# Filler products on TensorE, expert choice dealt out between blocks two groups later, and three row buffers in the two routing stages of a two-layer graph network

### Which function is being tuned?

```python
xn = _layernorm(x)
x = x + gat(xn, edges) + mix(xn)                    # layer 0: attention over edges, then segment sums
xn = _layernorm(x)
gate = xn @ L0_ffn_Wg + L0_ffn_bg                   # routing 0: the two best of 8 experts for each row
x = x + sum over the two experts of (gelu(xn @ W1[e] + b1[e]) @ W2[e] + b2[e])
xn = _layernorm(x)
x = x + relu(gcn(relu(gcn(xn, W1)), W2)) + mix1(xn) # layer 1: two graph convolutions
xn = _layernorm(x)
probs = softmax(xn @ L1_ffn_gate_w + L1_ffn_gate_b) # routing 1: the best expert, with a capacity
x = x + probs_best * expert(xn)                     # rows past the capacity get nothing
```

### Which lines change?

In both routing stages `choose` and `place` become generators: each `yield` is a point at which VectorE's program takes up its next block. They handle group g-2 instead of g-1, in steps between the blocks of group g. `disp` holds three groups. TensorE's `rank` comes in the middle of a group, and ahead of each group's first transposition TensorE gets six products whose results are never read (`keep_warm`). In routing 1 ScalarE makes the normalised rows, `scale` takes a group in one instruction, and the weights are loaded in the stage before. In normalise_edges the 52 transposes come ahead of the folding of weights, and every other copy back goes to ScalarE. In edge_steps three VectorE instructions take the place of four of GpSimd.

```diff
+def keep_warm(nc, out, still, moving, n):
+    for _ in range(n):
+        nc.tensor.matmul(out, still, moving, start=True, stop=True)
 # edge_steps
-                nc.gpsimd.tensor_scalar(inside[:, :, :], fl[:, :, :], 0.0, float(P - 1), ALU.max, ALU.min).then_inc(told, 1)
-                nc.gpsimd.tensor_tensor(runs[:, :, :], fl[:, :, :], inside[:, :, :], ALU.subtract).then_inc(told, 1)
-                nc.gpsimd.tensor_scalar(runs[:, :, :], runs[:, :, :], 8192.0, None, ALU.mult).then_inc(told, 1)
-                nc.gpsimd.tensor_tensor(runs[:, :, :], runs[:, :, :], fd[:, :, :], ALU.add).then_inc(told, 1)
+                nc.vector.tensor_scalar(outside[:, :, :], fl[:, :, :], 0.0, float(P - 1), ALU.max, ALU.min).then_inc(told, 1)
+                nc.vector.tensor_tensor(outside[:, :, :], fl[:, :, :], outside[:, :, :], ALU.not_equal).then_inc(told, 1)
+                nc.vector.scalar_tensor_tensor(runs[:, :, :], outside[:, :, :], 16384.0, fd[:, :, :], ALU.mult, ALU.add).then_inc(told, 1)
 # normalise_edges, TensorE: the loop of 52 transposes moved up to here
+                keep_warm(nc, fold[3][:, 0:D], m.ident[:, :], m.gram[:, 0, 0:D], 4)
+                for q in range(NQ4):
+                    ...
                 pe.wait_ge(s["weights"], 16 * 9)
 # normalise_edges, the copies back: VectorE the even ones, ScalarE the odd ones
-                for q in range(NQ4):
+                for q in range(0, NQ4, 2):
+                for q in range(1, NQ4, 2):
+                    act.wait_ge(s["unturned"], q + 1)
+                    nc.scalar.copy(...).then_inc(s["copied"], 1)
 # both routing stages, VectorE (routing 1 takes 3 steps at a time while i < CHOSEN = 3)
-                for g in range(NGR + 1):
+                for g in range(NGR + 2):
+                    first = choose(g - 2) if g >= 2 else iter(())
+                    second = place(g - 2) if g >= 2 else iter(())
+                    for i in range(G):
+                        if g < NGR:
+                            finish(G * g + i)
+                            if i > 0:
+                                stats(G * g + i - 1)
+                        for _ in range(4):
+                            next(first if i < CHOSEN else second, None)
+                        if i == CHOSEN - 1:
+                            for _ in first:
+                                pass
+                    for _ in second:
+                        pass
                     if g < NGR:
-                        for k in range(G * g, G * g + G):
-                            finish(k)
-                            if k > G * g:
-                                stats(k - 1)
                         stats(G * g + G - 1)
                         variance(g)
-                    if g >= 1:
-                        choose(g - 1)
-                    if g < NGR:
                         normalise(g)
-                    if g >= 1:
-                        place(g - 1)
 # both routing stages, TensorE
                 def turn_normal(k):
-                    pe.wait_ge(s["xn_ready"], k + 1)
                     if k >= 2:
                         pe.wait_ge(s["xt_ready"], k - 1)
+                    if k % G == 0:
+                        keep_warm(nc, bank[4 + k % 2][:, 0:D], m.ident[:, :], m.m0[:, 0, :], 6)
+                    pe.wait_ge(s["xn_ready"], k + 1)
...
+                        if g >= 2 and k % G == CHOSEN - 1:
+                            rank(g - 2)
-                    if g >= 1:
+                    if 1 <= g <= NGR:
                         gate(G * g - 1)
-                        pe.wait_ge(s["counted"], g)
...
 # both: three buffers of rows
-                        dve.wait_ge(sent[g % 2], 32 * G * (g // 2))
+                        dve.wait_ge(sent[g % DG], 32 * G * (g // DG))
 # routing 1, VectorE scales a group at once, ScalarE normalises
-                    V.tensor_scalar(us[:, k % 4, 0:MH], m.agg[:, k, :], m.dinv[:, k:k + 1], None, ALU.mult).then_inc(s["u_ready"], 1)
+                    V.tensor_tensor(us[:, g % 2, :, 0:MH], m.agg[:, part, :], m.dinv[:, part].unsqueeze(2).to_broadcast([P, G, MH]),
+                                    ALU.mult).then_inc(s["u_ready"], 1)
+                def normal(g):
+                    act.wait_ge(s["shifted"], g + 1)
+                    ...
+                        nc.scalar.activation(disp[g % DG][:, i, 0:D], rows_of(k), ACT.Identity, bias=shift[:, k:k + 1],
+                                             scale=m.rstd[:, k:k + 1]).then_inc(s["xn_ready"], 1)
 # routing 1: its weights are loaded during the second convolution
-                sp.dma_start(w2[0:MH, :], a["L1_gnn_W2"]).then_inc(s["weights"], 16)
+                    sp.dma_start(m.last_w2[0:MH, :], a["L1_gnn_W2"]).then_inc(s["later"], 16)
```

More of the change, by code:

```diff
@@ L895, in normalise_edges @@
         blank = sb("blank", [P, 1, RW])
-        s = {n: m.sem("ne_" + n) for n in "blank blanked logw turned back cols rowps rows colps exps exped unturned done chain".split()}
+        s = {n: m.sem("ne_" + n) for n in "blank blanked logw turned back cols rowps rows colps exps exped unturned done copied chain".split()}
         wfct, wq, wkt, wvt = (sb(n, [P, KC, D]) for n in ("wfct", "wq", "wkt", "wvt"))
@@ L1051, in _ @@
                     nc.scalar.activation(al[:, o], al[:, o], ACT.Exp).then_inc(s["exped"], 1)
+                for q in range(1, NQ4, 2):
+                    act.wait_ge(s["unturned"], q + 1)
+                    nc.scalar.copy(exv[:, :, 4 * q:4 * q + 4, :].rearrange("p c j h -> p j c h"),
+                                   bank[q % 4][:, :].rearrange("p (j c h) -> p j c h", j=4, h=H)).then_inc(s["copied"], 1)
             @block.tensor
             def _(pe):
+                keep_warm(nc, fold[3][:, 0:D], m.ident[:, :], m.gram[:, 0, 0:D], 4)
+                for q in range(NQ4):
+                    pe.wait_ge(s["logw"], min(4, (16 * q + 15) // CS + 1))
+                    if q >= 4:
+                        pe.wait_ge(s["back"], q - 3)
+                    for i in range(4):
+                        last = nc.tensor.transpose(bank[q % 4][:, i * P:(i + 1) * P], top[:, (4 * q + i) * P:(4 * q + i + 1) * P], m.ident[:, :])
+                    last.then_inc(s["turned"], 1)
                 pe.wait_ge(s["weights"], 16 * 9)
@@ L1089, in fold_out @@
                     last.then_inc(s["m0_made"], 1)
[L1091 to L1097, removed]
                 fold_out()
@@ L1353, in _ @@
                             nc.gpsimd.indirect_dma_start(m.buf0_d, bass.IndirectOffsetOnAxis(ap=m.slots[:, e, k:k + 1], axis=0),
[L1354 to L1357, removed]
+                                                         disp[:, g % DG, i, :], None, bounds_check=m.buf0_d.shape[0] - 1,
+                                                         oob_is_err=False).then_inc(sent[g % DG], 16)
+                for u in range(DG):
+                    pool.wait_ge(sent[u], 32 * G * ((NGR + DG - 1 - u) // DG))
             @block.vector
@@ L1566, in gate @@
                     pe.wait_ge(s["xt_ready"], k + 1)
-                    if i == 0 and g >= 2:
-                        pe.wait_ge(s["g_back"], g - 1)
+                    if i == 0 and g >= 1:
+                        pe.wait_ge(s["g_back"], g)
                     for q in range(KC):
@@ L1572, in gate, with rank @@
                     last.then_inc(s["g_made"], 1)
+                def rank(g):
+                    pe.wait_ge(s["counted"], g + 1)
+                    if g >= 2:
+                        pe.wait_ge(s["slots"], g - 1)
+                    flat = both[:, :, :].rearrange("p b e -> p (b e)")
+                    nc.tensor.matmul(ranks(g), tri[:, :], flat, start=True, stop=True)
+                    nc.tensor.matmul(totals(g), m.ones[:, :], flat, start=True, stop=True).then_inc(s["totals"], 1)
                 mix(0)
@@ L1966, in _ @@
                 pipeline(sp, NB, 1, (0, load))
+                if which == 1:
+                    sp.wait_ge(s["later"], 64)
                 if which == 0:
@@ L2236, in finish_and_route1 @@
         bank = [ctx.enter_context(nc.psum_tensor(f"fr_bank{i}", [P, 512], F32)) for i in range(8)]
-        s = {n: m.sem("fr_" + n) for n in ("weights masks ones u_ready ut_made ut_ready made res_ready stat chain var std xn_ready "
-                                           "xt_made xt_ready g_made g_back l_in exped counted totals t_ready p_ready r_ready slots "
-                                           "sent0 sent1 experts res_out").split()}
-        sent = [s["sent0"], s["sent1"]]
+        s = {n: m.sem("fr_" + n) for n in ("masks ones u_ready ut_made ut_ready made res_ready stat chain var std xn_ready "
+                                           "xt_made xt_ready g_made g_back l_in exped counted totals t_ready p_ready r_ready slots shifted "
+                                           "sent0 sent1 sent2 experts res_out").split()}
+        sent = [s["sent0"], s["sent1"], s["sent2"]]
```

(98 more changed lines are left out.)

134 lines of the change are left out of this document (83 added, 51 removed).

### Where does the old version spend its time?

One profiled execution on the slowest core, in us unless ns is written; L12 is line 12 of the kernel. 1 busy time (PEld: TensorE's weight loads), 2 busy tenths in 40 slices (PEclk: granted clock), 3 DMA queues, 4 the chain that ended last, 5 costly groups with the idle time before them and its releaser, 6 DMA issues. The chain is left out here.

```text
span 5242.9 us, 62004 instructions
## 1 busy us (share of the span) xinstructions
PE 3541.3 (68%) x13904; PEld 2780.2 (53%) x13905; DVE 2519.1 (48%) x6004; ACT 1048.0 (20%) x2215; POOL 3048.6 (58%) x2898
## 2 busy tenths in 40 slices
PE   3956666666499976998655555554455555577998
PEld 3734344443377765887544444444444444465665
DVE  5467887777613553222644434444333333363434
ACT  0122222221299911332100000000000000042111
POOL 2077777776399934322377777776777777722111
PEclk9976766776699987999565666665555555567999
DMA  4398778777688863222411111112111111132221
GB/s 106 107 245 245 240 241 243 243 242 228 200 272 273 253 211 105 67 71 87 138 33 32 33 32 33 34 31 46 32 32 33 33 33 33 29 117 90 73 79 34
DMA packets 437413, 617.01 MB, mean 118 GB/s; under 512 B 104714, under 2 KB 315466, under 8 KB 437003
## 3 DMA queue, kind: packets, MB, share of 16 engines
q1 hardware_dynamic: 306767, 391.02, 23.5%
q0 software_dynamic: 107728, 200.97, 15.6%
q10 hardware_dynamic: 22812, 23.86, 1.8%
HBM read 418.38 MB, written 211.62 MB: 120 GB/s over the span
## 5 line engine op out<-in xcount | busy, mean ns | idle before, releaser
L1928 POOL DMA_INDIRECT big<-t_d,src_tiles x1564 | 1492.5, 954 | 622.2 <-issue 454.0
L2151 PE MATMUL v_bank<-big,v_oh 128*128 x3328 | 687.6, 393 | 921.0 <-POOLq L1924 862.3
L2151 PEld LDWEIGHTS v_bank<-big,v_oh 128*128 128x128 f32 x3328 | 654.3, 301 | 996.9 <-issue 996.9
L735 POOL DMA_INDIRECT big<-xl_d,src_steps x832 | 788.9, 948 | 264.7 <-issue 227.3
L875 PE MATMUL se_z_ps<-big,se_oht 128*128 x1664 | 696.5, 575 | 361.2 <-DVE se_z L775 314.2
L2006 DVE TENSOR_TENSOR big<-big,v_bank 128x64 f32 x1664 | 367.1, 221 | 1143.6 <-PE v_bank L2151 920.2
L875 PEld LDWEIGHTS se_z_ps<-big,se_oht 128*128 128x128 f32 x1664 | 430.0, 279 | 627.3 <-issue 547.2
L1176 POOL TENSOR_TENSOR ae_v<-ae_v,ex 128x2048 f32<-128x2048 f32 x104 | 380.6, 3674 | 92.4 <-DMA ae_v<-xj_d 91.4
L775 DVE TENSOR_TENSOR se_z<-se_z_ps,big 128x528 f32<-128x528 f32 x416 | 292.2, 702 | 256.5 <-DMA big<-xl_d,src_steps 248.3
L1218 PE MATMUL ae_sums<-ae_v,ae_oh 128*128 128x266 f32 x1664 | 393.8, 394 | 25.8 <-ACT ae_oh L1167 21.6
L1218 PEld LDWEIGHTS ae_sums<-ae_v,ae_oh 128*128 128x128 f32 x1664 | 309.0, 191 | 110.6 <-issue 58.5
(11 more groups left out here) (495 smaller groups left out, 4938.1 us busy)
## 6 DMA issues: line engine op xcount, KB each, us to landing
xj_d<-big SPq DMA_DIRECT2D x208, 528.0 KB, 3.4
ae_v<-xj_d SPq DMA_DIRECT2D x208, 528.0 KB
se_dlb<-dlr_d SPq DMA_DIRECT2D x104, 256.0 KB, 5.1
big<-t_d,src_tiles POOLq DMA_INDIRECT x1564
buf_d<-ne_blank SPq DMA_DIRECT2D x4, 4112.0 KB
e_xs<-buf_d SPq DMA_DIRECT2D x56, 258.0 KB, 2.9
big<-xl_d,src_steps POOLq DMA_INDIRECT x832
cp_y<-y_d SPq DMA_DIRECT2D x14, 896.0 KB, 7.4
```

Source lines behind the costliest of these rows:

```text
L735: nc.gpsimd.indirect_dma_start(half_of(u)[:, k, :], None, table, bass.IndirectOffsetOnAxis(ap=m.src[:, t:t + 1], axis=0)).then_inc(landed[ ...
L1928: nc.gpsimd.indirect_dma_start(rows[:, t % RING, :], None, table, bass.IndirectOffsetOnAxis(ap=m.srct[:, t:t + 1], axis=0)).then_inc(lande ...
L2151: last = nc.tensor.matmul(bank[u][:, k * MH:(k + 1) * MH], oh[:, u, k, :], of_block(rows, at[k]), start=True, stop=True)
```

### What were the times without the change?

| what | value |
|---|---|
| median of 3 runs | 5233.2 us |
| the profiled execution: its own time | 5244.6 us |
| the profiled execution: its span in the trace | 5242.9 us |
| TensorE busy, share of the span | 68% |
| GpSimd busy | 58% |
| VectorE busy | 48% |
| mean granted TensorE clock | 0.735 |
| 1950 to 2000 us (in routing 0): TensorE, VectorE busy; granted clock | 34.81, 27.21 us; 0.74 |
| 4650 to 4700 us (in routing 1): TensorE, VectorE busy; granted clock | 37.44, 33.57 us; 0.64 |

### Did it help?

Faster: a run takes 1.7% less time than it did.

The changed kernel takes 5145.28 us, the median of four runs (5144.1 to 5154.3), beside 5234.92 us for the kernel before: a ratio of 0.9829, with a 95% interval of 0.9812 to 0.9846. It is 89.6 us faster.

A forecast was written before the change was run, and what follows sets the result against it. It took the order at a group's border to bound routing 0, with GpSimd bounding it after the change. Terms of 30 + 36 + 17 + 4 = 87 us gave 5146 us; it predicted 5148 us, range 5112 to 5188 us.

The forecast's parts named there:

- 30 us in routing 0: Routing 0: choosing and placing leave the group border, GpSimd's sends then bound the stage; 30 us saved.
- 36 us in routing 1: Routing 1: about 5.5 us for each of seven groups, less 4 us for delay, plus 2 us for weights.
- 17 us in normalise_edges: normalise_edges: VectorE's long scans begin some 15 us sooner, and shared copies give 2 us more.
- 4 us in edge_steps: edge_steps: GpSimd's work that goes lay at the stage's end, worth about 4 us.
- the idle time per group: Routing 0: GpSimd idles 7.62 us per group; without waits six periods would give back 46 us.
- the further 8 us kept back for waits and contention: Routing 0: some waits and contention of transfers stay, beside GpSimd's later first group; 30 us taken, not 46 us.
- its main step: Routing 1: border waits of 1.81 and 2.46 us lie behind choosing and placing, half clock follows; about 5.5 us a group.
- the 4 us kept back for the extra group of delay: Routing 1: handling groups one group later costs 4 us, taken off the stage's gain.
- the weights loaded ahead: Routing 1: weights that are there already save 2 us.
- The strongest way to the other side: Routing stages: clock stays at half, six products lie on 14 groups' path, 86 us; 5290 us; slower had chance 0.02.
- the earlier transposes: normalise_edges: without the folding ahead of the transposes, VectorE's long scans begin some 15 us sooner.
- the copies shared with ScalarE: normalise_edges: sharing the copies back gives 2 us more.

### Why was the prediction right in its sum, and where its steps missed?

Predicted were 5148 us, from 30 us in routing 0, 36 us in routing 1, 17 us in normalise_edges and 4 us in edge_steps (these sum to 87 us, that is, to 5146 us). Measured were 5145.3 us, with 30.6, 37.1, 14.1 and 3.9 us in the traces, 85.7 us in all. The main cause of the 89.6 us is that the groups of the two routing stages follow one another faster. These stages give 67.7 us, 3.1 us of it ahead of routing 1's first product, and they owe it to different parts of the change.

**Routing 0: the bound was right, the terms offset each other.** The prediction held that TensorE waited at each group's border for choosing and placing, that GpSimd's 14 sends of about 1.27 us would bound a group once that was gone, and that this gives 30 us. GpSimd's 98 sends do stand back to back for 127 us in the changed kernel, where they took 163 us before. But the idle time per group had been read off one border, 7.62 us, and made 46 us; there were gaps at five of the six borders, and they sum to 38.7 us. The first send came 5.3 us later in the stage, not 8 us. Of the further 8 us kept back for waits and contention 3 us came: each send grew from 0.976 to 0.991 us and its issue gap a little, so that the stretch from the first send to the last fell by 35.7 us. The filler plays no part in this stage's time: without the filler products routing 0 took 175.3 us, with them 176.3 us, and the filler added to the kernel before gave 1.7 us, which is no more than the scatter of this stage, although it raised the granted clock there from 0.77 to 0.85. What a half clock would cost in the new order was not measured, since the clock was 0.89 even without the filler. What paid is the new order, in which choosing and placing are done two groups later, away from the border, together with the third buffer that it needs.

**Routing 1: the sum was right, its main step missed what carries it.** The prediction put the whole gain down to the two waits at a border that lie behind choosing and placing: "the half clock follows them too ... I expect gaps to remain: about 5.5 us for each of seven groups". The filler had no term of its own. The period did fall by 5.3 us, for six periods, 32.0 us; the 4 us kept back for the extra group of delay did not occur (ahead of the first group's scores the stage is 2.7 us shorter, behind the last group's 0.7 us longer), and the weights loaded ahead gave 3.1 us, not 2 us. But removing the waits does not by itself bring the full clock. Measured apart, everything in the change but the filler shortens this stage by 1.5 us (172.8 to 171.3 us), which is within the scatter, the filler alone by 12.6 us (to 160.2 us), and both together by 34.0 us (to 138.8 us). With the new order TensorE does the same products, but without filler it rests 1.61 us at the border until the first normalised row block is there, and behind that rest the 128x256 product takes 1.06 us and not 0.60 us for 16 us of a 20.5 us group; the granted clock is 0.56 over these groups, that is, mostly at 1.2 GHz. With six filler products in the rest it is 0.97, nearly always at 2.4 GHz. The filler alone raised it to 0.87 and yet gave only a third of the gain, since TensorE then waited for VectorE, 4.38 us at one border, which still had choosing, normalising and placing to do there. Order and clock need one another here: the gains apart sum to 14.1 us and together they are 34.0 us. One thing is not separated: "everything but the filler" holds the move of normalising to ScalarE, for which TensorE rests at the border, and the new order with VectorE normalising and without filler was not run, so the order by itself may be worth more than 1.5 us. The Trainium skill, "TensorE: Matmul & The Clock Gate", section "HAM oscillation — how this bites in real kernels", describes such a loop, in which a wait in each round sends the array back to the slow clock so that every round starts cold. This trace agrees as to the loop, half clock behind each of the six borders without filler, but the waits in the Trainium skill's case last some 3 to 5 us, and here 1.61 us did it.

**The strongest way to the other side did not occur.** It was that the filler would run at half clock on the path, 1.0 us a product. Six products took 2.75 us, 0.46 us each. That is longer than the 1.61 us rest of routing 1 that they fill, so some 1 us a group is on the path (an estimate, the difference of the two), and the higher clock more than pays for it.

**A loss inside the gain.** The prediction noted that ScalarE gets more to do and put no price on it. The price is 7.7 us in one run: with normalising left on VectorE routing 1 took 131.1 us instead of 138.8 us. Seven row blocks take 3.55 us on ScalarE and 2.35 us on VectorE, and the copies of transposed blocks that TensorE's gate products wait for stand behind them: 9.1 us of waits, beside 0.5 us with VectorE normalising. Part of the price is the clock, 0.90 beside 0.95 over the stage's products; the two parts are not separated. The Trainium skill, "ScalarE: Activation LUTs", section "Rules for kernel authors", advises VectorE for plain additions and multiplications; the runs agree, 0.59 us against 0.41 us for one row block by itself.

**The third buffer is a condition of the new order.** The prediction did not speak of it. With two buffers and all else as changed the kernel took 5286.6 us, more than before the change: placing two groups later brings the sends of group g-2 right ahead of the normalising of group g, which then waited 16.7 us in each of five groups of routing 0. Whether it is also a gain by itself is open. In the kernel before, VectorE already waited for those sends, 11.5 us over five groups of routing 0, so a third buffer in the old order might give up to about that much of the 30.6 us (an estimate from that wait); it was not run.

**normalise_edges and edge_steps.** The prediction gave 15 us to the earlier transposes and 2 us to the copies shared with ScalarE. Putting only the transposes back cost 15.2 us; the shared copies gave nothing that can be seen, and this 2 us term is the one that failed. Behind the exponentials TensorE's 52 transposes ran at a median of 0.421 us, against 0.306 us before, and VectorE and ScalarE waited for them between copies, so TensorE and not the copying paced the end of the stage. In edge_steps GpSimd's last four instructions ended the stage before, and it ends 3.9 us sooner; no run put them back, and in the six kernels that have the new form it ended after 82.5 to 84.7 us, where it ended after 86.4 us before, so the gain is 2 to 4 us.

How finely the choosing is dealt between blocks does not show in the routing stages: in one piece, still away from the border, they took 0.9 and 0.7 us more. The whole kernel was 12.4 us slower by its median, in stages that this edit doesn't touch, and that is not explained. It also stays open whether the 11.5 us between the two traces in the convolutions have any cause but the scatter of runs; no experiment was made on it.

### What carries over to other kernels?

Where TensorE rests once per round, read the same product's time on both sides of the rest: if it doubles, a few discarded products in the rest can be worth more than the rest itself (32.5 us here, for seven rests that sum to 11.1 us), but only if the engine that TensorE waits for next has room; take its work off the border in the same step. Before pricing the clock, ask which engine paces the stage once the waits are gone: where GpSimd's sends stood back to back, the filler was worth nothing. Work that is put off by a round holds its buffers a round longer, so the buffers must grow with it.

### What did the runs show of the hardware?

In routing 1 without filler a rest of 1.61 us in TensorE's work, behind some 2 us at the full clock, was followed by about 16 us of products at half clock, although TensorE was busy nearly all of them; the full clock came back only close to the next border. In the changed kernel rests of 1.21 and 1.57 us remained one transposition behind the filler, and the products after them ran at full speed (0.61 and 1.10 us). A rest of 2.21 us, at the last group's border, stood behind the filler too, and there the 128x8 products of one block took 0.57 us at first and 0.86 us within 3 us. So the filler does not rule out a fall, and from these rests no single length can be named at which the clock falls; what stood ahead of them differed.

GpSimd's sends were hardly slowed when the stage around them became denser: 15 ns each (0.976 to 0.991 us), while the transfers' share of the DMA engines was 0.89 over the first 33 us of the sends.
